# Two-layer graph attention on 8192 nodes: the second layer's below mask by an adding DMA in six blocks of a pass, by VectorE in two

## What was changed

In blocks 1, 3, 5, 9, 11 and 15 of each pass (96 of 256), GpSimd issues a DMA, once the above mask is made, that adds the mask slot onto the edge slot in place, byte by byte: 64 + (-64) gives 0, so the edge slot then holds the below mask. TensorE waits for that DMA in these blocks and reads the edge slot as the below mask. In blocks 7 and 13 of each pass (32 of 256) VectorE makes the below mask by xor as before. TensorE multiplies 66 and 66 columns in all these 128 blocks, and 66 and 132 in the other 128. The third compare of a block is ScalarE's in 116 blocks and VectorE's in 140; before, ScalarE had it in 148 and VectorE in 108. GpSimd's root for the layer norm stands between the DMA issues.

```diff
-LEAN_BLOCKS = {STEADY: (1, 4, 7, 10, 13), SPLITTING: (3, 8, 13), CLOSING: (3, 8, 13)}
-THIRD_ON_ACT = {STEADY: (1, 3, 5, 7, 9, 11, 12, 13, 15), SPLITTING: (0, 2, 4, 6, 8, 10, 12, 14, 15),
-                CLOSING: (1, 3, 5, 6, 8, 10, 11, 12, 13, 15)}
+SPLIT_BY_DVE = (7, 13)
+CHUNK = 2048
+SPLIT_BY_DMA = (1, 3, 5, 9, 11, 15)
+THIRD_ON_ACT = {STEADY: (1, 3, 5, 7, 9, 12, 15), SPLITTING: (0, 2, 4, 6, 8, 10, 14),
+                CLOSING: (1, 3, 5, 6, 8, 10, 12, 13)}
...
+        below_ready = [sem(f"below_ready{i}") for i in range(2)]
...
             def other_branch(g):
-                if g in lean:
+                if g in by_dve:
...
         def _(pool):
...
+            def leave_below(g):
+                k = by_dma.index(g)
+                pool.wait_ge(pos_ready, g + 1)
+                if k > 1:
+                    pool.wait_ge(below_ready[k % 2], 16 * (k // 2))
+                nc.gpsimd.dma_start(edge[g % EDGES][:, :], mask[g % MASKS][:, :],
+                                    accum_op=ALU.add, max_dma_last_dim=CHUNK
+                                    ).then_inc(below_ready[k % 2], 16)
...
+            for g in range(blocks):
+                p, c, _, _ = at(g)
+                if p and c == 10 and kind_of(p - 1) == CLOSING:
+                    root(passes[p - 1][1])
+                if g in by_dma:
+                    leave_below(g)
+            root(slabs - 1)
...
         def _(pe):
...
-                if g in lean:
-                    pe.wait_ge(neg_ready, lean_before(g) + 1)
+                if g in by_dve:
+                    pe.wait_ge(neg_ready, by_dve.index(g) + 1)
+                if g in by_dma:
+                    k = by_dma.index(g)
+                    pe.wait_ge(below_ready[k % 2], 16 * (k // 2 + 1))
...
-                        if g in lean:
+                        if g in by_dve or g in by_dma:
+                            below_mask = neg if g in by_dve else edges
...
-                            last = nc.tensor.matmul(banks[b][:, below_at:below_at + C], lhs(neg),
-                                                    below, start=False, stop=end,
+                            last = nc.tensor.matmul(banks[b][:, below_at:below_at + C],
+                                                    lhs(below_mask), below, start=False, stop=end,
```

More of the change, by code:

```diff
@@ L764, in kind_of @@
         return SPLITTING if p == 0 or k == slabs - 1 else STEADY
-    lean = [g for g in range(blocks) if g % nb in LEAN_BLOCKS[kind_of(g // nb)]]
-    lean_before = lambda g: sum(b < g for b in lean)
+    by_dve = [g for g in range(blocks) if g % nb in SPLIT_BY_DVE]
+    by_dma = [g for g in range(blocks) if g % nb in SPLIT_BY_DMA]
     strips = rows // STRIP
@@ L1126, in _, with root @@
             pool.wait_ge(half_ready, 1)
-            for k in range(slabs):
+            def leave_below(g):
[6 more added lines that the diff above has]
+                                    ).then_inc(below_ready[k % 2], 16)
+            def root(k):
                 pool.wait_ge(spread_ready, k + 1)
```

## What the kernel has to compute

```python
def _L1_gnn_ref(x, adj, W, attn_src, attn_dst):
    h = (x @ W.T).reshape(n, H, HEAD_DIM)              # n = 8192, H = 4, HEAD_DIM = 32
    e_src = jnp.sum(h * attn_src, axis=-1)
    e_dst = jnp.sum(h * attn_dst, axis=-1)
    e = leaky_relu(e_src[:, None, :] + e_dst[None, :, :], 0.2)
    e = jnp.where((adj == 0)[:, :, None], -jnp.inf, e)
    alpha = jax.nn.softmax(e, axis=1)
    return jnp.einsum('ijh,jhd->ihd', alpha, h).reshape(n, -1)

x = _layernorm(x + _L0_gnn_ref(adj, x, L0_gnn_Ws, L0_gnn_a))
x = _layernorm(x + _L1_gnn_ref(x, adj, L1_gnn_W, L1_gnn_attn_src, L1_gnn_attn_dst))
```

## The kernel as it stood

| | us |
|---|---|
| median of 3 runs | 2476.76 (2473.65 to 2477.15) |
| profiled execution, own time | 2478.34 |
| its span in the trace | 2476.6 |
| PE / DVE / ACT busy over the span | 2329.6 / 2211.8 / 2177.4 |
| PE / DVE / ACT busy from 1040 us to 2476 us (second layer) | 1354.48 / 1317.40 / 1320.01 |

### Its profile

One profiled execution on the slowest core, in us unless ns is written; L12 is line 12 of the kernel. 1 busy time (PEld: TensorE's weight loads), 2 busy tenths in 40 slices (PEclk: granted clock), 3 DMA queues, 4 the chain that ended last, 5 costly groups with the idle time before them and its releaser, 6 DMA issues.

```text
span 2476.6 us, 104924 instructions
## 1 busy us (share of the span) xinstructions
PE 2329.6 (94%) x49481; PEld 2317.2 (94%) x49481; DVE 2211.8 (89%) x2223; ACT 2177.4 (88%) x1663; POOL 39.2 (2%) x25
## 2 busy tenths in 40 slices
PE   4999999999999999479999899999999999999996
PEld 4999999999999999479999899999999999999996
DVE  7999898988889897678999899999999998899997
ACT  6998888888888886289999999998999999999994
POOL 0000000000000000000000000000000000000001
PEclk7999999999999999789999999999999999999998
DMA  6899999999999996275777667675677766676663
GB/s 232 333 375 385 372 389 363 394 367 382 377 370 383 379 377 242 85 231 180 230 227 229 184 220 235 208 232 197 212 218 227 226 210 203 206 232 231 212 223 138
DMA packets 369007, 663.59 MB, mean 268 GB/s; under 512 B 63616, under 2 KB 326592, under 8 KB 349120
## 3 DMA queue, kind: packets, MB, share of 16 engines
q1 hardware_dynamic: 368576, 656.89, 75.1%
HBM read 578.03 MB, written 78.81 MB: 265 GB/s over the span
## 4 chain that ended last, share of the span: by engine, by line
PE 35%; ACT 10%; DVE 6%; issue 5%; DMA 1%; POOL 0%; POOLq 0%; SPq 0%; DVEq 0%
PE l_bank L1165 18%; PE l_bank L1162 9%; ACT l_mask L936 9%; PE l_bank L1155 4%; PE l_bank L1158 4%; DVE l_mask L1008 3%; DVE l_mask L1017 2%; DMA l_edge<-edge_bytes 1%; ACT l_values L947 1%; DVE l_neg L1025 0%; DVE l_rest L998 0%; ACT l_values L942 0%; DVE l_sums L1035 0%; POOL l_rstd L1129 0%; DMA l_s_rows<-score_rows 0%
## 5 line engine op out<-in xcount | busy, mean ns | idle before, releaser
L936 ACT ACTIVATE l_mask<-l_s_rows,l_t_neg 128x2048 int8<-128x2048 f32 x660 | 1260.8, 1991 | 25.8 <-PE l_bank L1165 22.8
L1162 PE MATMUL l_bank<-l_values,l_edge 128*128 128x66 f16 x12288 | 1099.1, 193 | 36.2 <-DVE l_mask L1017 17.1
L1162 PEld LDWEIGHTS l_bank<-l_values,l_edge 128*128 128x128 fp8e4 x12288 | 1084.2, 98 | 38.0 <-DVE l_mask L1017 23.4
L1165 PE MATMUL l_bank<-l_values,l_mask 128*128 128x132 f16 x12288 | 1101.9, 222 | 4.6 <-issue 4.2
L1165 PEld LDWEIGHTS l_bank<-l_values,l_mask 128*128 128x128 fp8e4 x12288 | 1087.8, 97 | 7.9 <-issue 7.6
L732 PE MATMUL l_bank<-l_values,l_mask 128*128 128x129 f16 x8192 | 930.6, 220 | 29.2 <-DVE l_neg L604 28.6
L732 PE MATMUL l_bank<-l_values,l_neg 128*128 128x129 f16 x8192 | 930.4, 220 | 0.0
L1017 DVE SCALAR_TENSOR_TENSOR l_mask<-l_mask,l_edge 128x2048 int32<-128x2048 int32 x256 | 586.1, 2289 | 95.2 <-ACT l_mask L936 36.5
L732 PEld LDWEIGHTS l_bank<-l_values,l_mask 128*128 128x128 fp8e3 (+1 forms) x8192 | 633.0, 98 | 31.9 <-DVE l_neg L604 30.9
L508 ACT ACTIVATE l_mask<-l_s_rows,l_t_neg 128x1024 int8<-128x1024 f32 x512 | 546.0, 1138 | 106.6 <-PE l_bank L732 106.6
L732 PEld LDWEIGHTS l_bank<-l_values,l_neg 128*128 128x128 fp8e3 (+1 forms) x8192 | 633.5, 98 | 0.0
(11 more groups left out here) (82 smaller groups left out, 635.2 us busy)
## 6 DMA issues: line engine op xcount, KB each, us to landing
l_adj_sb<-adj SPq DMA_DIRECT2D x128, 2048.0 KB, 11.1
l_edge<-edge_bytes SPq DMA_DIRECT2D x512, 512.0 KB, 4.8
edge_bytes<-l_next_edge SPq DMA_DIRECT2D x128, 512.0 KB, 5.7
l_s_rows<-score_rows SPq DMA_DIRECT2D x16, 1024.0 KB, 8.2
l_feat_t<-x_t SPq DMA_DIRECT2D x8, 512.0 KB, 6.6
l_s_rows<-score_rows SPq DMA_DIRECT2D x8, 512.0 KB, 11.2
l_x_sb<-x SPq DMA_DIRECT2D x8, 512.0 KB, 10.7
x<-l_x_sb SPq DMA_DIRECT2D x8, 512.0 KB, 12.7
```

The source lines that it names most:

```text
L936: last = nc.scalar.activation(tile_of(mask[g % MASKS], t), row_of(p), ACT.Sign, bias=bias_of(g, t), scale=-1.0)
L1162: nc.tensor.matmul(banks[b][:, below_at:below_at + C], lhs(edges), below, start=begin and within == 0, stop=False, skip_group_check=True)
L1165: last = nc.tensor.matmul(banks[b][:, below_at:above_at + C], lhs(pos), both, start=False, stop=end, skip_group_check=True)
```

## Expected

VectorE was to become the fullest engine and the bound: 32 us saved, up to some 20 us more, less a third of the gain for remaining DMA waits, about 30 us in sum; predicted 2446 us, range 2412 to 2545 us.

## Timing with the edit

New time over old: 1.2936, so slower.

The changed kernel takes 3201.3 us (median of 4 runs, 3193.19 to 3228.1) against 2476.95 us for the kernel before in the same comparison: a ratio of 1.2936, 95% interval 1.2866 to 1.3005. It is 724 us slower.

What follows compares the result with a forecast made beforehand.

Steps and rivals of the forecast that it cites:

- The engines' saving is 32 us, and up to 20 us more: Second layer: VectorE, then fullest, swaps 32 xors for 32 compares, 32 us less; closing idle time gives up to 20 more.
- About 10 us of DMA fit into the ring of four slots, and what is left costs a third of the gain: Four slots of mask and edges hide about 10 us of TensorE's DMA wait; remaining waits cost a third of the gain.
- one slot's round: Edge load (about 5 us), the and, the DMA, 4 to 6 us of matmuls, set against four blocks of about 5.2 us.
- The add's load on the DMA engines: Second layer's DMA engines, already 68.3% filled by the queue, 3.6 us of a block for 1 MB, also carry the adds.
- The likeliest case: The forecast of 2446 us: VectorE bounds the second layer, some DMA waits remain, about 30 us gained.
- the forecast's way to the slower side: Adds at one and a half times the load's cost bring DMA engines to 5.6 us a block: about 2555 us.

## Review

### Why the prediction was wrong

Forecast were 2446 us in a range of 2412 to 2545 us; measured were 3201 us. The main cause: an adding DMA of 1 MB takes 10.4 us of all 16 DMA engines and 16.7 us to land, and 96 blocks wait for one. With the DMA and its wait left out the kernel took 2424 us. With the adds run where nobody waited for them it took 2952 us, since edge loads and adds together filled the engines; with the wait on TensorE's path as well it is 3201 us.

- *The engines' saving is 32 us, and up to 20 us more.* Right. With the DMA and the wait for it left out and all else as changed, the kernel took 2423.7 us, 50 us less than before, with the three engines level at 471 to 476 us of 500. From 1100 to 2300 us VectorE was the fullest by a little, as forecast, with 1132.6 of 1200 us.
- *About 10 us of DMA fit into the ring of four slots, and what is left costs a third of the gain.* This is the first step that failed. In place of the DMA, a pure delay of 10.8 us on GpSimd, with no load on the DMA engines, cost 385 us, over seven times the gain, and one of 7.5 us cost 150 us; a line through these two single runs ends near 5 us hidden, which is an estimate. The add itself landed after 16.7 us, beyond the 10 us counted on. The count had added up one slot's round against four blocks of 5.2 us. The likely reason, which no run tests by itself, is that it left out how full three engines are: what TensorE loses in one wait it has no slack to win back, and the compares and edge loads of a slot begin only when TensorE has left it. The trace of the changed kernel shows both sides in turn: TensorE 643.7 us idle for the add, ScalarE 484.7 us for TensorE:

```profile
PE l_bank L1180 <- DMA l_edge<-l_mask: 643.7, 67, 14.7
ACT l_mask L939 <- PE l_bank L1183: 484.7, 63, 14.6
```

- *The add's load on the DMA engines.* This is the second step that failed. The likeliest case gave it no price, and the forecast's way to the slower side priced an add at one and a half edge loads, 5.5 us, for 2555 us. The mechanism of that sentence, engines running out and edges and masks coming late, is what happened; its size was wrong: 10.4 us against 3.66 us for a block's edge loads, 2.8 times. With the price as measured the same sum gives 3.6 + 6/16 x 10.4 = 7.5 us a block in place of 5.3 (94 blocks in 500 us before; the 2555 us follow from 5.3 and not from the 5.2 of the step above), 256 x 2.2 = 563 us more, about 3040 us. So by this sum, an estimate, that term alone is most of the loss.
- *Why the add is dear.* The same DMA as a plain copy, with all waits kept, cost the engines 2.9 us, landed in 7.2 us and left the kernel at 2655 us. So it is the adding, not the route from one tile to another nor GpSimd's issue, that makes 546 of the 777 us between the kernel and its form without a DMA. The copy's pieces came out at 4 KB and the add's at 2 KB, but small pieces alone do not explain the price. Before the change nearly all of the DMA packets, the edge loads' among them, were under 2 KB:

```profile
DMA packets 124948, 109.56 MB, mean 219 GB/s; under 512 B 27872, under 2 KB 124079, under 8 KB 124079
...
q1 hardware_dynamic: 124847, 107.97, 68.3%
```

  That is 0.683 x 500 / 107.97 x 1.049 = 3.3 us of all engines for a plain 1 MB (from 1500 to 2000 us, most of it loads from edge_bytes and not from a tile). The Trainium skill ("Collectives: The Full Stack", section "The bandwidth ceiling: the fold count and why AG ≠ RS ≠ AR") puts the half rate of a ReduceScatter, in rings of cores, down to the add's two source reads, with a measured ratio of 1.93 to the copying AllGather. Here, from tile to tile on one core, the ratio is 3.6 to the copy and 3.1 to the smaller plain packets, more than two reads in place of one would make, and the measurement decides. An add of 32-bit words, which came out in pieces of 512 bytes, took 9.1 us for 1 MB and 2997 us in all, so what the add is paid by stays open.

How the 777 us divide between load and wait isn't settled: alone the load cost 529 us and a delay of 10.8 us cost 385 us, which is more than the whole, so they overlap. A delay of 16.7 us without load on the DMA engines was not tried. Drawn on along the two delays, 235 us of loss for 3.3 us of delay, it would cost some 800 us. By this estimate the time to land would by itself account for the whole loss, as the load on the engines does for most of it; both come from the add, which alone on the engines is 9.6 us of transfer.

### What to carry to other kernels

Price a DMA that computes by a run of its own, in time of all the engines for a megabyte, before it replaces an operation: here it cost 10.4 us of engines that had 30% to spare, to save 1.6 us of TensorE or 2.28 us of VectorE a block. When several engines are level, a wait in the chain between them is hidden only as far as the ring's free time, not its length (here about 5 us by estimate, with a ring of four blocks of 5.3 us); test that with a bare delay of the size in question. To tell a transfer's load from its latency, run it once with nobody waiting, and once as a delay that moves nothing.

### What the runs showed of the hardware

- An adding DMA from tile to tile moved 109 GB/s with all 16 engines to itself, shown from 2029 to 2035 us of the changed kernel:

```profile
DMA packets 322, 0.65 MB, mean 109 GB/s; under 512 B 2, under 2 KB 3, under 8 KB 322
...
q0 software_dynamic: 319, 0.65, 108.0%
q1 hardware_dynamic: 3, 0.00, 0.1%
...
l_edge<-edge_bytes SPq DMA_DIRECT2D x2, 512.0 KB, 12.4
```

- When two queues both had pieces at the engines, they took turns piece by piece, and the dear pieces held up the other queue. From 2036 to 2038 us of the changed kernel 92 packets of the add took 93.2% of the engines' time and 93 of SyncE's queue 18.6%:

```profile
q0 software_dynamic: 92, 0.19, 93.2%
q1 hardware_dynamic: 93, 0.10, 18.6%
```

  Edge loads of 512 KB landed in 4.8 us in the whole of the kernel before, 6.9 us beside adds in pieces of 2 KB, 12.3 us beside those adds with nobody waiting, and 5.5 us beside adds in pieces of 512 bytes. The Trainium skill ("DMA: Bandwidth & Descriptors", section "SWDGE vs HWDGE vs iDMA") says that an engine goes round-robin between its queues; the trace agrees from 2036 to 2038 us. It does not show it from 2029 to 2035 us: the two edge loads counted in the view above, issued from 2028.7 us on, moved next to nothing in those 6 us, so a load can also stand behind an add that is under way. Why is not shown.
- The waits cost TensorE clock as well. In the changed kernel the granted clock fell from 1.00 to 0.50, from the 2.4 to the 1.2 GHz level, while TensorE was idle for 11.1 us, and from 2041 to 2044 us, with TensorE at work again since 2039.8 us, it still had a mean of 0.53. TensorE was busy for 2371.8 us, against 2232.6 us for the same matmuls in the run without the add and its wait: 139 us more.
